# First layer's expert weights: spread over the partitions by loads from DRAM in place of selection matmuls

## The diff under test

The block's weights are turned in full precision (no split in two parts), copied to SBUF and stored to DRAM (`store_weights`, 16 rows of 2 KB a block). For each expert SyncE then loads its row into all 128 partitions (`spread_weight`, 256 KB), into a ring of four buffers, each of which is loaded again when the product four steps before it is made. The selection matrix, the matmuls with it and the split of the weights go. The clears are placed at one in four steps up to step 117, in place of eight in a row of each 16; the gathers of the second layer's pathway rows stand at other steps.

```diff
-        def spread(n):
-            b, k = divmod(n, E0)
-            w.wait_ge(*setup_dve.at(0, "sel"))
-            w.wait_ge(*route_act.at(b, "wT"))
-            if n >= 1:
-                w.wait_ge(*z_made.at(n - 1, "z"))
-            e.matmul(bank[3], sel[:, k, :], wT[b % 2], start=True, stop=True).then_inc(
-                *spread_made.up(n, "z"))
...
         def scale_input(n):
             b = n // E0
-            w.wait_ge(*spread_made.at(n, "z"))
+            w.wait_ge(w_spread[n % W_RING], 16 * (n // W_RING + 1))
...
-            e.tensor_tensor(z[n % 3], x0T[b % 3], bank[3], ALU.mult).then_inc(*z_made.up(n, "z"))
+            e.tensor_tensor(z[n % 3], x0T[b % 3], w_all[n % W_RING], ALU.mult).then_inc(*z_made.up(n, "z"))
...
+        def store_weights(b):
+            w.wait_ge(*route_act.at(b, "wT"))
+            e.dma_start(w_rows[E0 * b:E0 * (b + 1), :], wT[b % 2]).then_inc(w_stored[b % 2], 16)
+
+        def spread_weight(n):
+            b = n // E0
+            w.wait_ge(w_stored[b % 2], 16 * (b // 2 + 1))
+            if n >= W_RING:
+                w.wait_ge(*z_made.at(n - W_RING, "z"))
+            e.dma_start(w_all[n % W_RING], w_rows[n:n + 1, :].broadcast_to([P, BLK])).then_inc(w_spread[n % W_RING], 16)
...
-        for g in range(END):
-            if g < TABLES and g % 16 == 0 and g // 16 + 4 < NBLK:
+        for g in range(WT, END):
+            due(g, WT, store_weights)
+            if 0 <= g - WT < NZ0:
+                spread_weight(g - WT)
+            if 0 <= g < TABLES and g % 16 == 0 and g // 16 + 4 < NBLK:
                 load_x(g // 16 + 4)
-            if g % 16 >= CLEAR and 8 * (g // 16) + g % 16 - CLEAR < 2 * CLEARS:
-                clear(8 * (g // 16) + g % 16 - CLEAR)
+            if g >= 0 and g % 4 == 1 and g // 4 < 2 * CLEARS:
+                clear(g // 4)
...
-            b, k = block_at(g, GATHER, TILES)
-            if b >= 0:
-                store_pathway(TILES * b + k)
+            b, k = block_at(g, 1, 16)
+            if b >= 0 and k in GATHER:
+                store_pathway(TILES * b + GATHER.index(k))
```

More of the change, by code:

```diff
@@ L36 @@
 LO = 32
+W_RING = 4
 RSQRT_SEED = 0x5F3759DF
@@ L129 @@
     -39, -36, -35, -28, -27, -26, -24, -20, -16, -15, -14, -13)
-UNIT, BEST, MASK, GATE_EXP, WEIGH, W_HI, SPLIT, WT = -12, -11, -10, -9, -8, -7, -6, -5
+UNIT, BEST, MASK, GATE_EXP, WEIGH, W_TOK, WT = -12, -11, -10, -9, -8, -7, -6
 PROD = (-34, -32, -31, -30)
@@ L139 @@
 AW, MLP, TABLES, PARTS = 40, 89, 98, 129
-GATHER, CLEAR, CLEARS = 3, 8, 15
+GATHER, CLEARS = (2, 3, 5, 6), 15
 TILES_AT = (150, 189)
@@ L187, in build @@
     ident, ones, iota = const[:, 0:128], const[:, 128:256], const[:, 256:272]
-    sel_raw = whole("sel_raw", [P, E0])
     x1 = whole("x1", [P, NBATCH, P])
@@ L196, in build @@
     terms = [whole(f"terms{k}", [P, P, E0 // 2 + 1]) for k in range(2)]
-    wT = [whole(f"wT{k}", [P, BLK], F32R) for k in range(2)]
+    wT = [whole(f"wT{k}", [P, BLK])[0:E0, :] for k in range(2)]
     style = whole("style", [P, 2, NBATCH])
@@ L206, in build @@
              for k, byte in enumerate((*zh_byte, *zl_byte))]
-    sel = at(R, 0, "sel", [P, E0, P], F32R)
+    w_all = several(W_RING, R, 0, "w_all", [P, BLK])
     wqkv = [at(J, 0, f"wqkv{h}", [P, E0, 3, P], F32R) for h in ("hi", "lo")]
@@ L222, in build @@
     second_way, put, less, grown = several(4, J, 0, "gate", [P, TILES, E0])
-    whl = several(2, J, 0, "whl", [P, TILES, LO + E0])
     sn = at(J, 0, "sn", [P, E0])
@@ L349, in build @@
     sorted_rows = [nc.dram_tensor(f"sorted{k}", (SORTED_ROWS, ROW), F32, kind="Internal").ap() for k in range(2)]
+    w_rows = nc.dram_tensor("w_rows", (NBLK * E0, BLK), F32, kind="Internal").ap()
     pw_rows = nc.dram_tensor("pw_rows", (NBATCH, P, 2 * P), F32, kind="Internal").ap()
     planes = nc.dram_tensor("planes", (PAD_ROWS + 2 * NTOK, P), F32, kind="Internal").ap()
-    loaded = {n: semaphore("ld_" + n) for n in ("const", "p64", "p0", "sel", "x1", "p1", "tabs", "idval", "tok",
+    loaded = {n: semaphore("ld_" + n) for n in ("const", "p64", "p0", "x1", "p1", "tabs", "idval", "tok",
                                                 "pm64", "pm32", "p2")}
@@ L357, in build @@
     w_loaded = [semaphore(f"w_loaded{k}") for k in range(len(stage))]
+    w_stored = [semaphore(f"w_stored{k}") for k in range(2)]
+    w_spread = [semaphore(f"w_spread{k}") for k in range(W_RING)]
     ff_loaded = [semaphore(f"ff_loaded{k}") for k in range(E1)]
@@ L361, in build @@
     pw_stored = [semaphore(f"pw_stored{k}") for k in range(2)]
-    pw_loaded = [semaphore(f"pw_loaded{k}") for k in range(NBLK)]
+    pw_loaded = semaphore("pw_loaded")
     rows_zeroed = [semaphore(f"rows_zeroed{k}") for k in range(2)]
@@ L371, in build @@
     setup_dve = signal("setup_dve", *numbered("style", "squares", "added", "seed", ("n", 9), "sn",
-                                              "sig", "awmax", "awless", "awinv", "aw", "sel"))
+                                              "sig", "awmax", "awless", "awinv", "aw"))
     setup_act = signal("setup_act", "tanh", "awexp")
-    zeroed = signal("zeroed", "whl0", "whl1", "wT0", "wT1", "row")
+    zeroed = signal("zeroed", "row")
     weight_hi = signal("weight_hi", "w")
@@ L388, in build @@
     outs_act = signal("outs_act", *numbered(("s", 4), ("x", 4)))
-    route_act = signal("route_act", "square", "exp", "tok", "hi", "wT")
+    route_act = signal("route_act", "square", "exp", "tok", "wT")
     route_pe = signal("route_pe", "logits", "turned")
@@ L393, in build @@
         "log", ("top", 4), "top", ("idx", 4), "gate", "none", "less", "pick0", "pick1", "first", "second", "both", "put",
-        "mask", "weigh", "sum", "inv", "w", "lo"))
-    spread_made = signal("spread_made", "z")
+        "mask", "weigh", "sum", "inv", "w"))
     z_made = signal("z_made", "z")
@@ L608, in weights_turned @@
         def weights_turned(b):
-            w.wait_ge(*route_dve.at(b, "lo"))
+            w.wait_ge(*route_act.at(b, "tok"))
             for j in range(TILES):
-                i = turn(bank[7][0:LO + E0, col(j)], whl[b % 2][:, j, :])
+                i = turn(bank[7][0:E0, col(j)], w_tok[b % 3][:, j, :])
             i.then_inc(*route_pe.up(b, "turned"))
-        def spread(n):
-            b, k = divmod(n, E0)
-            w.wait_ge(*setup_dve.at(0, "sel"))
-            w.wait_ge(*route_act.at(b, "wT"))
-            if n >= 1:
-                w.wait_ge(*z_made.at(n - 1, "z"))
-            e.matmul(bank[3], sel[:, k, :], wT[b % 2], start=True, stop=True).then_inc(
-                *spread_made.up(n, "z"))
         def project_hi(n):
@@ L765, in mix_begin @@
                 w.wait_ge(*feat_dve.at(b, "g0"))
-            elif not own_mix(b - 1):
-                w.wait_ge(*z_made.at(NZ0 - 1, "z"))
-            else:
+            elif own_mix(b - 1):
                 w.wait_ge(*feat_act.at(b - 1, "s3"))
@@ L916, in _ @@
                 project_lo(g)
-            if 0 <= g + 4 < NZ0:
-                spread(g + 4)
             if g == MLP:
@@ L1001, in setup @@
             e.tensor_scalar(aw, aw_tmp[:, 2, :], aw_tmp[:, 3, 1:2], None, ALU.mult).then_inc(*setup_dve.up(0, "aw"))
-            w.wait_ge(loaded["sel"], 16)
-            e.tensor_copy(sel, sel_raw.unsqueeze(2).broadcast_to([P, E0, P])).then_inc(*setup_dve.up(0, "sel"))
         def product(b, j):
@@ L1329, in pathway @@
             w.wait_ge(*norm_act.at(b, "n1z3"))
-            w.wait_ge(pw_loaded[b], 16)
+            w.wait_ge(pw_loaded, 16 * (b + 1))
             if b > 0:
@@ L1528, in _ @@
             step(route, 3)
-            due(g, SPLIT, weights_lo)
             due(g, TOP, top_score)
@@ L1672, in route_exp, with weights_out @@
             e.activation(grown, less, ACT.Exp).then_inc(*route_act.up(b, "exp"))
-        def weights_hi(b):
-            w.wait_ge(*zeroed.at(0, "whl1"))
+        def weights_out(b):
             w.wait_ge(*route_dve.at(b, "w"))
@@ L1678, in weights_hi @@
                 w.wait_ge(*attn_dve.at(b - 3, "w_out"))
+                w.wait_ge(*route_pe.at(b - 3, "turned"))
             e.activation(w_tok[b % 3], w_bank, ACT.Copy).then_inc(*route_act.up(b, "tok"))
[L1680 to L1683, removed]
         def weights_copied(b):
@@ L1687, in weights_copied @@
             if b > 1:
[L1688 to L1691, removed]
+                w.wait_ge(w_stored[b % 2], 16 * (b // 2))
+            e.activation(wT[b % 2], bank[7][0:E0, :], ACT.Copy).then_inc(*route_act.up(b, "wT"))
         def round_z(n):
@@ L1876, in _ @@
             due(g, GATE_EXP, route_exp)
-            due(g, W_HI, weights_hi)
+            due(g, W_TOK, weights_out)
             due(g, WT, weights_copied)
@@ L1998, in spread_results @@
                                  res[t % RES_RING], None).then_inc(res_written[t % RES_RING], 16)
[L2000 to L2003, removed]
         e.memset(zero_row, 0.0).then_inc(*zeroed.up(0, "row"))
@@ L2015, in _ @@
             due(g, VALS + 7, scale_values)
```

(15 more changed lines are left out.)

## The program it belongs to

```python
w = jax.nn.softmax(masked, axis=-1)            # (tokens, 16 experts)
def moe_proj(p):
    y = jnp.einsum('nc,ech->neh', x, p)        # every expert on every token
    return jnp.einsum('ne,neh->nh', w, y)
q = moe_proj(q_proj); k = moe_proj(k_proj); v = moe_proj(v_proj)
```

## Where the time went without the edit

| | |
|---|---|
| times of three runs | 871.56, 881.29, 880.49 us (median 880.49) |
| profiled execution | 875.3 us, span 873.4 us |
| TensorE busy | 704.7 us (81%) |
| VectorE busy | 630.9 us (72%) |
| ScalarE busy | 542.1 us (62%) |
| GpSimd busy | 514.0 us (59%) |
| moved by DMA | 67.74 MB, 78 GB/s over the span |
| chain that ended last | TensorE 45%, VectorE 23%, ScalarE 10%, issue 9%, GpSimd 6% |

### Its profile

One profiled execution on the slowest core, in us unless ns is written; L12 is line 12 of the kernel. 1 busy time (PEld: TensorE's weight loads), 2 busy tenths in 40 slices (PEclk: granted clock), 3 DMA queues, 4 the chain that ended last, 5 costly groups with the idle time before them and its releaser, 6 DMA issues.

```text
span 873.4 us, 12740 instructions
## 1 busy us (share of the span) xinstructions
PE 704.7 (81%) x3283; PEld 521.2 (60%) x3283; DVE 630.9 (72%) x1816; ACT 542.1 (62%) x1555; POOL 514.0 (59%) x473
## 2 busy tenths in 40 slices
PE   2122798999999999998899999987668987778991
PEld 1011575777777877776687777764435654455660
DVE  3797888788898898988979687776798663412432
ACT  5513344477877777776467687758676665356660
POOL 4945789795885976958654243542132555645551
PEclk9999999999999999999999999999899999779996
DMA  7500089492881901010021011151122221215325
GB/s 222 184 0 12 12 142 127 97 158 53 136 120 51 164 7 42 6 31 19 0 84 50 12 49 41 40 192 45 37 76 71 69 59 59 65 58 167 110 75 159
DMA packets 81766, 67.74 MB, mean 78 GB/s; under 512 B 6816, under 2 KB 74560, under 8 KB 81568
## 3 DMA queue, kind: packets, MB, share of 16 engines
q1 hardware_dynamic: 75616, 53.36, 29.0%
q0 software_dynamic: 6080, 13.58, 4.6%
HBM read 33.28 MB, written 33.63 MB: 77 GB/s over the span
## 4 chain that ended last, share of the span: by engine, by line
PE 45%; DVE 23%; ACT 10%; issue 9%; POOL 6%; another core or an unknown queue 3%; DMA 2%; SPq 2%; POOLq 0%; DVEq 0%; ACTq 0%
PE bank L631 6%; PE bank L632 6%; PE bank L638 5%; PE bank L872 4%; POOL av_l L1938 4%; PE bank L549 4%; ACT terms L1747 3%; PE bank L892 3%; DVE z_l L1172 2%; PE bank L620 2%; PE bank L690 2%; PE bank L692 2%; PE bank L691 2%; DVE osum_l L1053 2%
## 5 line engine op out<-in xcount | busy, mean ns | idle before, releaser
L1944 POOL TENSOR_TENSOR zl_l<-z_l,zh_l 128x512 fp32r<-128x512 f32 x128 | 166.3, 1303 | 122.3 <-ACT zh_l L1697 121.7
L1747 ACT ACTIVATE terms<-bank,w_out_l 128x128 f32<-128x128 f32 x512 | 164.4, 500 | 73.9 <-PE bank L692 61.7
L1938 POOL TENSOR_TENSOR av_l<-sc_l,kd_l 128x512 f32<-128x512 f32 x124 | 150.6, 1247 | 34.3 <-ACT sc_l L1640 29.3
L631 PE MATMUL bank<-zh_l,wqkvhi_l 128*128 128x512 f32 x384 | 155.0, 404 | 2.3 <-ACT qT_l L1706 2.3
L632 PE MATMUL bank<-zh_l,wqkvlo_l 128*128 128x512 f32 x384 | 153.1, 399 | 0.0
L1997 POOL DMA_INDIRECT planes<-res_l,dest_l x78 | 76.1, 975 | 91.3 <-ACT res_l L1864 49.2
L638 PE MATMUL bank<-zl_l,wqkvhi_l 128*128 128x512 f32 x384 | 113.0, 403 | 1.4 <-POOL zl_l L1944 1.4
L1172 DVE TENSOR_TENSOR z_l<-x0T_l,bank 128x512 f32<-128x512 f32 x128 | 87.1, 681 | 32.2 <-PE bank L620 30.0
L1697 ACT ACTIVATE zh_l<-z_l 128x512 fp32r<-128x512 f32 x128 | 85.4, 667 | 25.4 <-PE bank L638 20.1
L1501 DVE TENSOR_TENSOR hp_l<-sg_l,bank 128x256 f32<-128x256 f32 x78 | 32.7, 419 | 84.9 <-ACT sg_l L1852 45.8
L1053 DVE TENSOR_REDUCE osum_l<-av_l 128x32 f32<-128x512 f32 x128 | 82.7, 678 | 11.9 <-POOL av_l L1938 11.7
(11 more groups left out here) (289 smaller groups left out, 1531.7 us busy)
## 6 DMA issues: line engine op xcount, KB each, us to landing
sorted<-zero_row SPq DMA_DIRECT2D x30, 585.0 KB, 15.0
xs_l<-sorted SPq DMA_DIRECT2D x78, 65.0 KB
pw_rows<-pw_row_l SPq DMA_DIRECT2D x32, 128.0 KB
pw_l<-pw_rows SPq DMA_DIRECT2D x8, 512.0 KB, 3.8
parts_l<-planes SPq DMA_DIRECT2D x16, 256.0 KB
w_ff_l<-in_w_ff SPq DMA_DIRECT2D x8, 384.0 KB
xT_l<-in_xT SPq DMA_DIRECT2D x8, 256.0 KB, 7.6
x<-in_x_tok SPq DMA_DIRECT2D x1, 2048.0 KB, 9.7
```

The lines of the kernel that those rows point to most:

```text
L631: e.matmul(bank[i], wqkv[0][:, k, i, :], zh[n % RING], start=k == 0, stop=False)
L1747: e.activation(terms[four // 2][:, :, n % 8], ob[:, col(i)], ACT.Copy, bias=0.0, scale=w_out[b % 2][:, j, n:n + 1]).then_inc(*out_act.up(b ...
L1938: e.tensor_tensor(dst, p, v, ALU.mult).then_inc(*av_made.up(av_count(b, n)[0], "av"))
L1944: e.tensor_tensor(zl[n % RING], z[n % 3], zh[n % RING].bitcast(F32), ALU.subtract).then_inc(*z_split.up(n, "z"))
```

## A guess before measuring

The prediction took TensorE to set the pace in the expert stage (39.67 of 40 us busy), VectorE following with 35.77. Counting on 22 of the 29 us of removed matmuls, with loads mostly hidden, it gave 858 us, 80% range 838 to 880.

## Timing with the edit

New time over old: 1.0349, so slower.

The changed kernel takes 906.99 us (median of 10 runs, 903.83 to 910.98) where the kernel before takes 875.87 us (10 runs beside it, 871.04 to 881.29). The ratio is 1.0349, with a 95% interval of 1.0313 to 1.0384: slower by 3.5%. The profiled execution has a span of 909.8 us against 873.4 us.

The account below looks back on a forecast made before the run.

Parts of the forecast that it names:

- the product keeps about 681 ns with its second operand in SBUF: Expert steps: VectorE's product stays at about 681 ns after the move, so VectorE's work stays, about 422 us over the stage.
- So I count on 22 us of the 29: Expert steps: 128 selection matmuls leave TensorE, about 29 us at 0.23 us each; 22 us of that expected as gain.
- four loads and a clear take about 11 us of four steps of 12 us. That is tight: DMA in expert steps: at 144 GB/s a load takes 1.8 us, a clear 4.1 us; four buffers give lead.
- loads queue behind clears: Loads wait behind clears and SyncE's gather waits, 0.2 us more per step, about 905 us; slower by over 2%: 0.12.

## Review

### Why the prediction was wrong

**Main cause.** The change moved the second operand of VectorE's product from PSUM to SBUF, and a product of two SBUF operands and GpSimd's operations on SBUF hold each other up. Over the 128 expert steps the product went from 681 to 1204 ns, 66.7 us more of VectorE, in a stage in which VectorE was already busy 86% of the time; the stage grew from 473.8 to 506.5 us. With the operand put back in PSUM (a bank filled with a constant, so the kernel leaves the weights out) and everything else of the change kept, the product took 677 ns and the kernel 856.87 us against 870.86 us before, 1.6% faster instead of 3.5% slower. With the operand alone moved to SBUF in the kernel before, without any load of weights, it took 908.08 us and the product 1176 ns. With both operands in SBUF and the loads, but GpSimd's two large operations cut to a few elements, the product took 690 ns.

**The step that failed: "the product keeps about 681 ns with its second operand in SBUF".** The prediction gives no reason for it. The arithmetic is the same, and with GpSimd idle the product does take 0.68 us from SBUF; beside GpSimd's work it took 1204 ns on average. What was put at nothing is the neighbour. The kernel before had a warning, in rows that the prediction does not read: four attention products of the same size that VectorE makes from two SBUF operands. First their durations (min/median/max in ns, first and last start in us), then GpSimd's timeline and theirs (start, us):

```profile
L1046 DVE TENSOR_TENSOR av_l<-sc_l,kd_l x4: 685/1046/1076, 40.2 to 54.0; 128x512 f32<-128x512 f32 x4
...
36.04 15.38 POOL L1938 TENSOR_TENSOR av_l<-sc_l,kd_l 128x512 f32<-128x512 f32 x12 [1.83 <-ACT sc_l L1640]
55.52 1.07 POOL L1951 TENSOR_TENSOR osum_l<-osum_l,den_l 128x512 f32<-128x512 f32 x1 [4.10 <-DVE osum_l L1053]
...
40.22 1.08 DVE L1046 TENSOR_TENSOR av_l<-sc_l,kd_l 128x512 f32<-128x512 f32 x1
44.18 1.07 DVE L1046 TENSOR_TENSOR av_l<-sc_l,kd_l 128x512 f32<-128x512 f32 x1
49.33 1.02 DVE L1046 TENSOR_TENSOR av_l<-sc_l,kd_l 128x512 f32<-128x512 f32 x1
54.03 0.69 DVE L1046 TENSOR_TENSOR av_l<-sc_l,kd_l 128x512 f32<-128x512 f32 x1
```

The three long ones lie within GpSimd's work from 36.04 to 51.42 us, and the short one in its pause up to 55.52. The expert products from PSUM take 628 to 691 ns without exception, in a stage in which GpSimd is busy 68% of the time (323.6 of 473.8 us). That was enough to price the risk: 0.36 us for each product that meets GpSimd (1046 - 685 ns), an estimate of up to 46 us over 128 steps. Measured were 0.52 us on average (1204 - 681 ns).

**"So I count on 22 us of the 29", for the matmuls taken away (128 by 0.23 us).** With the operand in PSUM, and the loads in, the kernel is 14.0 us faster (870.86 - 856.87), and without the loads 16.5 us. The direction held and the size was too large. VectorE's 405 us of work in the steps are the same (the prediction had put them at 422), and a stretch of 459.8 us is left around them. Other engines have come nearer to the path: in the chain of work that ended last GpSimd has 21% in this kernel, where it had 6% before.

```profile
PE 38%; POOL 21%; DVE 16%; issue 11%; ACT 7%; another core or an unknown queue 2%; SPq 2%; DMA 2%; POOLq 0%; DVEq 0%; ACTq 0%
```

That this is what took the rest of the 22 us was not tested. How much of the 14 us is from the matmuls and how much from the clears, the gathers and the split of the weights, which the change moves or drops too, was not separated.

**The loads: "four loads and a clear take about 11 us of four steps of 12 us. That is tight".** They were fast enough, and there was more room than that. The 12 us come from one step of 3.01 us, while a step of the whole stage lasts 3.70 us (473.8 / 128); and the rate of 144 GB/s was no limit for the loads, since with the operand in PSUM all transfers together ran at 140 GB/s with the DMA engines busy 58% of the steps. In the waits of SyncE's queue after the change (us in total, times, longest us), the line that issues the loads waits most for the product, to free a buffer:

```profile
SPq L2032 <- DVE z_l L1152: 269.4, 99, 9.7
...
SPq L2014 <- DMA pw_row_l<-in_pw,tok_ids: 68.7, 28, 5.6
...
SPq L2032 <- DMA w_rows<-wT: 12.9, 8, 4.6
```

The other two rows are its waits for the gathers, and for the weights on their way to DRAM at the head of each of the 8 blocks. Both occur, and no row of VectorE's waits names a load of weights. With the operand in PSUM the loads cost 2.5 us at the medians, which is within the noise.

**The named way to the other side, "loads queue behind clears", about 905 us.** The time came out close to this and the reason was another: without any of the loads the kernel still took 898.98 us, 3.0% above the kernel before. A time that agrees does not confirm a mechanism.

**What follows from the long product.** The longer product delays the rounding on ScalarE, which now waits 52.7 us for it (5.2 us before), and through it TensorE. TensorE's busy share of the steps fell from 94% to 86% and its mean granted clock there from 0.99 to 0.95; how much of the 32.7 us in the steps is that clock was not separated. It is not needed for a loss of this size: in the kernel before with the operand alone moved to SBUF, the steps grew by 34.6 us with the clock at 0.99.

**How the two hold each other up.** The Trainium skill, page "SBUF — State Buffer", section "SBUF: two separate sides", says that VectorE instructions with two SBUF inputs and GpSimd instructions that read SBUF take turns at a shared pair of ports, the later one waiting until the earlier is done. The trace agrees in the main: the product takes 0.68 us with GpSimd idle, 1.62 and 1.70 us beside it, and GpSimd's pairs of attention products take 2.86 us instead of 2.40 to 2.44 before. One product waited longer than for the one operation that was under way (GpSimd, then VectorE):

```profile
83.54 7.03 POOL L1911 TENSOR_TENSOR av_l<-sc_l,kd_l 128x512 f32<-128x512 f32 x6
...
88.27 2.85 DVE L1152 TENSOR_TENSOR z_l<-x0T_l,w_all_l 128x512 f32<-128x512 f32 x1
```

GpSimd's run of six ends at 90.57 us and the product at 91.12, so the product let about two of them pass (an estimate from 7.03 / 6 = 1.17 us each). Why GpSimd's next one came first there is open. The same section says that DMA and the engines do not contend for SBUF; here too the runs agree, with 677 ns for the product beside the loads and 676 ns without them.

### What to carry to other kernels

Before an operand moves from PSUM to SBUF, look at what GpSimd does at that time: a VectorE operation that then reads two SBUF tensors may last until GpSimd's operation is done and its own time on top (here 1.6 to 1.7 us in place of 0.68, once 2.85), and GpSimd pays as well. The cost shows as a longer busy time and not as idle time, so compare the minimum with the median of like operations in the trace, in stretches where GpSimd works and where it rests. And an engine freed (here TensorE, of 128 matmuls) gains only what the other engines leave; here 15% more busy time of VectorE in the steps (405 to 467 us) took back more than the 14 us gained.

### What was not expected of the hardware

The profile counts the time in which VectorE and GpSimd hold each other up as busy time: after the change the longest product lasts 2851 ns in the trace, four times its own 680 ns, and no row of VectorE's waits shows it. The kernel with the operand in PSUM makes 128 loads that copy one DRAM row of 2 KB into 128 partitions, 256 KB each, beside 30 clears of 585 KB. All its transfers together ran at a mean of 140 GB/s over the steps, and the loads cost nothing that stands clear of the noise (2.5 us of 857).
